# Mixing the receptance inputs ahead of their projection in a recurrent layer with routed experts, with three smaller changes at the kernel's start

## The chip, the core and the metric

The kernel runs on one core of a Trainium2 chip. The metric is the time of one execution on the device, in microseconds (us); lower is better. The core has five engines that run their own instruction streams in order and meet at semaphores: TensorE (PE in the profile; its weight loads are PEld), VectorE (DVE), ScalarE (ACT), GpSimd (POOL) and SyncE (SP, which issues most transfers).

## The reference

For 16 sequences of 512 tokens with 128 channels, the rows are normalized and go two ways, which meet in a gated residual.

```python
xn = layernorm(x)                                   # (16, 512, 128)

# recurrent part: 16 heads of 8 channels
xx = shift_by_one_token(xn) - xn                    # first token: zeros come in
xr, xk, xv = (xn + xx * maa for maa in (maa_r, maa_k, maa_v))
r, k, v = xr @ Wr.T + br, xk @ Wk.T + bk, xv @ Wv.T + bv
# per head, chunk by chunk, with a decaying 8x8 state:
#   y = (r k^T * decay mask) v + (r @ state) * decay;  state = decay * state + (k * decay)^T v
s = y @ Wo.T + bo

# experts: 8 routed (top 2 of a softmax) and one shared, of width 512
probs = softmax(xn @ gate.T);  top_v, top_i = top_k(probs, 2)
routed = sum over the two of top_v * (silu(xn @ w1[e]) * (xn @ w3[e])) @ w2[e]
shared = sum over 8 slices n of (silu(xn @ w1s[n]) * (xn @ w3s[n])) @ w2s[n] / 8
out = x + s * silu(0.5 * shared + 0.5 * routed)
```

So `xr` equals `xn * (1 - maa_r) + shifted(xn) * maa_r`, and the projection of it is the same as two projections of `xn` and of `shifted(xn)` with weights scaled by channel.

## The kernel before

Numbers are held as two 16-bit halves (`xh`, `xl` for the normalized rows, `wh`, `wl` for the expert weights, `wph`, `wpl` for the projections), and a product is three matmuls: high by high, low by high, high by low. Everything is written by hand, engine by engine: a Python function per engine lists its instructions in order, and each wait names a semaphore.

**Start.** Rows are loaded sequence by sequence. VectorE takes the statistics (`dve_stats`), ScalarE the square root (`act_std`), VectorE reciprocal and shift (`dve_norm`), and the four tiles of a sequence are normalized by GpSimd (three, `pool_norm`) and by ScalarE or VectorE in turn. TensorE transposes them (`pe_flip`), ScalarE makes `xh`, TensorE subtracts it, ScalarE makes `xl` (`act_rest`), and TensorE computes the routing logits (`pe_gate`). The constants of the decay are four exponentials on ScalarE (`act_decays`), ahead of the first square root. The halves are transposed back by transfers into a staging buffer of `PAIRS` = 2 slots and stored as rows (`sp_pair`, `sp_pair_out`), from which routed tokens are gathered later. SP issues these in one program with the loads of the expert weights (`sp_weights`), so each waits for those ahead of it.

**Expert loop.** 206 steps (`NS`), one for each 128 columns of the hidden width of a unit of 512 tokens (or two for each unit of 256). In step `i`, TensorE does the up projection of step `i` (`pe_up`, six matmuls of 512 columns, lines 1565 to 1567) and then the down projection of step `i - LAG` with `LAG` = 3 (`pe_down`, lines 1592 to 1594). ScalarE takes Silu (`act_up`, line 808), VectorE multiplies (`dve_up`, line 1239, into one of two buffers), ScalarE casts the product to its high half (`act_split`, line 812), VectorE subtracts for the low half (`dve_split`, line 1243). `pe_up(i)` waits for the product of step `i - 2`. The first 24 steps (`EXACT`) multiply in 32 bits and have no split. Beside these steps the engines do the routing (`dve_choose` to `dve_dest`, steps 0 to 24), the splitting of expert weights into halves (`act_split_w`, `dve_split_w`, up to step 29), one-hot matmuls that sort the tokens (`pe_hot`, from `HOT_FIRST`), the softmax of the routing (`act_route` at step 26, `dve_gates` at step 29), and late constants (steps 72 to 92).

**Projection parts.** Receptance and key projections are done inside the expert loop, in 32 parts of 512 tokens: receptance parts 0 to 15, then key parts 16 to 31, one every fourth step from step 75 (`PART_STEP`). A part is six matmuls at the end of a TensorE step (`pe_part`, line 1613): three for the unshifted and three for the shifted columns, with weights scaled by channel. One step later ScalarE adds the bias (`act_part`, line 844), one more step later VectorE multiplies by the decay (`dve_part`, line 1253), and SP stores both.

**Last stage.** Sixteen units of the recurrence proper, with the values projected in place, and the gated output.

## Time and profile before

| | |
|---|---|
| three timed runs | 693.02, 693.06, 696.84 us (median 693.06) |
| the profiled execution | 697.17 us on the device, of which 694.9 us from the first instruction to the last |
| mean granted clock of TensorE in it | 0.982 of full speed |
| busy | TensorE 645.7 us, VectorE 519.8, ScalarE 465.4, GpSimd 436.7 |

A row of a timeline has the start, the duration, the engine, the line of the kernel, the operation, `out<-in` by the program's names with the size, and in brackets the idle time ahead of it with what ended that. Durations of one engine overlap a little with those of the next instruction, so a pace is read from start to start.

### The profile page before, as it was taken

The page shows a single profiled execution, that of the slowest core. Times are in us where ns is not written, and L with a number is a line of the kernel's source. Part 1 is how long each engine was busy: PE and PEld are TensorE (multiplying, and loading weights), DVE is VectorE, ACT ScalarE, POOL GpSimd, SP SyncE. Part 2 cuts the span into 40 slices and gives each one's busy share as a digit, 9 for nine tenths or more (in the row PEclk, how much of TensorE's full clock was granted, in tenths as well). Part 3 has the DMA queues.
Part 4 walks back from the last instruction along what each step waited for, and adds up shares of the span by engine and source line. Part 5 has one row for each costly group of instructions (what it writes and reads, how often), then busy time and mean ns, then how long its engine had stood idle before and what let it go on. Part 6 is the DMA issues. An engine that isn't in the chain of part 4 may idle for free.

```text
span 694.9 us, 21777 instructions
## 1 busy us (share of the span) xinstructions
PE 645.7 (93%) x8298; PEld 445.4 (64%) x8298; DVE 519.8 (75%) x989; ACT 465.4 (67%) x913; POOL 436.7 (63%) x493
## 2 busy tenths in 40 slices
PE   1889899799999999999999999999997899999993
PEld 1646576566666666666666667887885677777772
DVE  5979898766667786666666666666664899999996
ACT  4864696766666666666666666566665788888872
POOL 4820002657777777776776767676655588888783
PEclk9999999999999999999999999999998999999997
DMA  8946757523233445555443545454735577777752
GB/s 241 190 109 172 137 137 187 117 67 76 67 86 75 126 123 140 160 142 130 126 127 117 141 131 156 116 142 120 119 110 164 157 224 209 234 231 238 213 166 62
DMA packets 145175, 100.50 MB, mean 145 GB/s; under 512 B 67442, under 2 KB 121844, under 8 KB 145076
## 3 DMA queue, kind: packets, MB, share of 16 engines
q1 hardware_dynamic: 135988, 80.47, 43.4%
q0 software_dynamic: 9088, 18.63, 10.7%
q8 instruction: 71, 1.16, 0.7%
q14 instruction: 28, 0.23, 0.1%
HBM read 51.08 MB, written 34.47 MB: 123 GB/s over the span
## 4 chain that ended last, share of the span: by engine, by line
PE 70%; DVE 12%; ACT 7%; POOL 4%; issue 3%; DMA 3%; SPq 0%; POOLq 0%; DVEq 0%; ACTq 0%
PE banks L1565 11%; PE banks L1567 11%; PE banks L1566 11%; PE banks L1613 6%; PE banks L1592 5%; PE banks L1593 5%; PE banks L1594 5%; PE banks L1638 3%; PE banks L1689 3%; PE banks L1709 3%; DVE hidden L1239 2%; POOL hidden L706 2%; ACT rows L850 2%; PE banks L1631 2%; DVE ffn L1017 1%
## 5 line engine op out<-in xcount | busy, mean ns | idle before, releaser
L670 POOL DMA_INDIRECT srows<-normed_rows,source x142 | 142.4, 1003 | 130.8 <-DMA normed_rows<-srows 76.9
L1243 DVE TENSOR_TENSOR hidden<-hidden 128x512 f16<-128x512 f32 x182 | 125.9, 691 | 116.6 <-ACT hidden L812 114.5
L812 ACT CAST hidden<-hidden 128x512 f16<-128x512 f32 x182 | 112.4, 618 | 127.1 <-DVE hidden L1239 126.3
L1239 DVE TENSOR_TENSOR hidden<-hidden,banks 128x512 f32<-128x512 f32 x206 | 140.3, 681 | 22.2 <-ACT hidden L808 22.2
L808 ACT ACTIVATE hidden<-banks 128x512 f32<-128x512 f32 x206 | 122.4, 594 | 38.8 <-PE banks L1567 38.6
L1592 PE MATMUL banks<-wwords,hidden 128*128 (+1 forms) x728 | 132.0, 220 | 1.5 <-DVE hidden L1243 1.4
L1593 PE MATMUL banks<-wwords,hidden 128*128 (+1 forms) x728 | 131.8, 219 | 0.0
L1594 PE MATMUL banks<-wwords,hidden 128*128 (+1 forms) x728 | 131.8, 219 | 0.0
L1565 PE MATMUL banks<-sx,wwords 128*128 128x512 f16 (+1 forms) x368 | 121.6, 330 | 0.9 <-DVE hidden L1239 0.7
L1567 PE MATMUL banks<-sx,wwords 128*128 128x512 f16 (+1 forms) x368 | 121.6, 330 | 0.0
L1566 PE MATMUL banks<-sx,wwords 128*128 128x512 f16 (+1 forms) x368 | 121.5, 330 | 0.0
L680 POOL DMA_INDIRECT expert_rows<-ybuf,dest x72 | 75.9, 1055 | 41.4 <-issue 19.5
L680 POOL DMA_INDIRECT expert_rows<-rows,dest x70 | 72.7, 1038 | 26.6 <-issue 19.2
L1592 PEld LDWEIGHTS banks<-wwords,hidden 128*128 128x128 f16 x728 | 71.4, 98 | 18.8 <-issue 2.0
L1324 DVE TENSOR_TENSOR wwords<-banks,wmat 128x1024 f32<-128x1024 f32 x64 | 75.3, 1218 | 10.2 <-PE banks L1689 9.9
L1593 PEld LDWEIGHTS banks<-wwords,hidden 128*128 128x128 f16 x728 | 71.4, 98 | 17.0 <-issue 0.3
L1594 PEld LDWEIGHTS banks<-wwords,hidden 128*128 128x128 f16 x728 | 71.4, 98 | 0.0
L1342 DVE SCALAR_TENSOR_TENSOR hidden<-banks,cst,hidden 128x256 f32<-128x256 f32 x128 | 61.5, 481 | 3.7 <-PE banks L1709 0.8
L1565 PE MATMUL banks<-xh,wwords 128*128 128x512 f16 x128 | 50.1, 391 | 6.7 <-DVE hidden L1239 6.5
L1567 PEld LDWEIGHTS banks<-sx,wwords 128*128 x368 | 35.9, 98 | 25.5
L1566 PE MATMUL banks<-xl,wwords 128*128 128x512 f16 x128 | 50.2, 393 | 0.0
L1567 PE MATMUL banks<-xh,wwords 128*128 128x512 f16 x128 | 50.0, 391 | 0.0
(215 smaller groups left out, 1322.4 us busy)
## 6 DMA issues: line engine op xcount, KB each, us to landing
rows<-x SPq DMA_DIRECT2D x32, 256.0 KB, 4.9
rows<-expert_rows SPq DMA_DIRECT2D x32, 256.0 KB, 3.8
normed_rows<-srows SPq DMA_DIRECT2D x16, 256.0 KB, 2.5
r_rows<-rows SPq DMA_DIRECT2D x16, 256.0 KB, 2.5
rd_rows<-rows SPq DMA_DIRECT2D x16, 256.0 KB, 2.4
stage<-r_rows SPq DMA_DIRECT2D x16, 256.0 KB, 3.8
k_rows<-rows SPq DMA_DIRECT2D x16, 256.0 KB, 2.3
kd_rows<-rows SPq DMA_DIRECT2D x16, 256.0 KB, 2.2
```

The source lines that it names most:

```text
L670: G.indirect_dma_start(srows[:, q % NXB, t, :, :].rearrange("p h d -> p (h d)"), None, rows_in, bass.IndirectOffsetOnAxis(source[:, at:at ...
L680: G.indirect_dma_start(rows_out, bass.IndirectOffsetOnAxis(dest[:, at:at + 1], 0), ring_of(q)[:, t, :], None).then_inc(sem[f"y_stored{q % ...
L808: A.activation(sg[:, i % 2, :], psum[2 * (i % 2)][:, :], ACT.Silu, scale=1.0 / SW).then_inc(sem["silu"], 1)
L812: A.copy(guh[:, i % 4, :], gu[:, i % 2, :]).then_inc(sem["gu_hi"], 1)
L1239: V.tensor_tensor(exact_gu[i % 4] if exact(i) else gu[:, i % 2, :], sg[:, i % 2, :], psum[2 * (i % 2) + 1][:, :], ALU.mult).then_inc(sem[" ...
L1243: V.tensor_tensor(gul[:, i % 4, :], gu[:, i % 2, :], guh[:, i % 4, :], ALU.subtract).then_inc(sem["gu_lo"], 1)
L1565: T.matmul(o, a, mh, start=True, stop=False)
L1566: T.matmul(o, a, ml, start=False, stop=False)
L1567: k = T.matmul(o, b, mh, start=False, stop=True)
L1592: T.matmul(o, guh[:, i % 4, s], a, start=(j == 0 and n == 0), stop=False)
L1593: T.matmul(o, guh[:, i % 4, s], b, start=False, stop=False)
L1594: k = T.matmul(o, gul[:, i % 4, s], a, start=False, stop=last)
```

## The change

Four things are changed.

1. Each receptance part is mixed before it is projected: VectorE adds the halves of 129 columns of four sequences to 32-bit values (`dve_xsum`), ScalarE multiplies the shifted columns by `maa_r` (`act_previous`), VectorE adds the unshifted columns times `1 - maa_r` (`dve_mix`), ScalarE casts the high half (`act_mix_high`), VectorE subtracts for the low half (`dve_mix_low`), and `pe_part` does three matmuls with unscaled weights. The five operations ahead of the part and the two behind it lie in different steps, from five steps before it to two steps after. Receptance parts come every sixth step from step 40, key parts every fourth from step 134.
2. The routing exponential is taken at the start, ahead of the expert loop, of all logits into a buffer of its own (`exps`); the second choice's value is picked from it by a product and a sum in `dve_gates`, which moves from step 29 to step 24. Four instead of two steps of the choice lie ahead of the loop, and the steps of the routing come one step sooner. `act_decays` moves from ahead of the normalization to behind it.
3. Square root, reciprocal and shift are done for two sequences at once, but for the last two.
4. The staging buffer has a third slot, in a part of `hidden` that the 32-bit steps leave free.

At the end of the loop SP issues two loads of the last stage (`sp_kd(1)`, `sp_rd(1)`) and one of receptance ahead of the first load of expert rows.

```diff
...
         srows = sb("srows", [P, NXB, TPU, 2, P], F16)
-        PAIRS = NXB * TPU // TPS
+        PAIRS = NXB * TPU // TPS + 1
         pairs = srows[:, :, :, :, :].rearrange("p q t h d -> p (q t) h d").rearrange("p (s t) h d -> p s t h d", t=TPS)
+
+        def pair_slot(s):
+            return spare_pair if s == PAIRS - 1 else pairs[:, s, :, :, :]
+
...
         exact_gu = [hidden[:, at * WIDE:(at + 1) * WIDE] for at in (4, 3, 7, 5)]
-        w2full = sb("w2full", [P, WIDTH])
+        w2_xsum = sb("w2_xsum", [P, 4 * (P + 1)])
+        w2full = w2_xsum[:, 0:WIDTH]
+        xsum = w2_xsum[:, :].rearrange("p (b i) -> p b i", b=4)
+        exps = hidden[:, 6 * WIDE:7 * WIDE].rearrange("p (t e) -> p t e", e=EXPERTS)
+        spare_pair = hidden[:, 2 * WIDE:3 * WIDE].bitcast(F16).rearrange("p (t h d) -> p t h d", t=TPS, h=2)
         RRING = 4
...
+
+        take = carve(stage[:, :, :].rearrange("p a b -> p (a b)"))
+        mixed = take([P, 512])
+        mix_hi, mix_lo = [take([P, 512], F16) for i in range(2)]
...
-        HOT_FIRST, HOT_SLOTS, HOT_LAG = 13, 9, 2
+        HOT_FIRST, HOT_SLOTS, HOT_LAG = 12, 9, 2
...
+        NORMS = [range(b, b + 2) for b in range(0, nb - 2, 2)] + [range(b, b + 1) for b in range(nb - 2, nb)]
...
-        ROUTE_AT = 6
+        ROUTE_AT = 5
...
         R_PARTS, PARTS = NA, 2 * NA
-        PART_STEP = 75
+        R_STEP, R_EVERY = 40, 6
+        K_STEP, K_EVERY = 134, 4
...
         def part_at(i):
-            n, r = divmod(i - PART_STEP, 4)
-            return n if r == 0 and 0 <= n < PARTS else None
+            n, r = divmod(i - R_STEP, R_EVERY)
+            if r == 0 and 0 <= n < R_PARTS:
+                return n
+            n, r = divmod(i - K_STEP, K_EVERY)
+            return R_PARTS + n if r == 0 and 0 <= n < PARTS - R_PARTS else None
+
+        def mixed_at(i):
+            n = part_at(i)
+            return n if n is not None and n < R_PARTS else None
...
                         sp_k(u)
-            sp_kd(0)
-            sp_rd(0)
+            for u in range(2):
+                sp_kd(u)
+                sp_rd(u)
+            sp_r(RRING - 1)
             sp_moe(0)
-            sp_r(RRING - 1)
-            sp_kd(1)
-            sp_rd(1)
             sp_moe(1)
...
             def act_route():
-                A.wait_ge(sem["route"], ROUTE_CHOSEN)
-                A.activation(ta[:, :, :], ta[:, :, :], ACT.Exp, scale=1.0 / SW).then_inc(sem["exps"], 1)
-                A.activation(top[1][:, :], top[1][:, :], ACT.Exp, scale=1.0 / SW).then_inc(sem["exps"], 1)
+                A.wait_ge(sem["route"], 2)
+                A.activation(exps[:, :, :], ta[:, :, :], ACT.Exp, scale=1.0 / SW).then_inc(sem["exps"], 1)
...
+            def act_previous(n):
+                A.wait_ge(sem["xsum"], n + 1)
+                if n == 0:
+                    A.wait_ge(sem["w_lo"], 3 * (EXPERTS + 1))
+                    A.wait_ge(sem["mix_in"], 48)
+                else:
+                    A.wait_ge(sem["mix_lo"], n)
+                A.mul(mixed[:, :].rearrange("p (b i) -> p b i", b=4), xsum[:, :, 0:P], mx[:, 0:1]).then_inc(sem["mix_prev"], 1)
+
+            def act_mix_high(n):
+                A.wait_ge(sem["mixed"], n + 1)
+                if n >= 1:
+                    A.wait_ge(sem["part"], n)
+                A.copy(mix_hi[:, :], mixed[:, :]).then_inc(sem["mix_hi"], 1)
+
...
             act_minus_one()
+            for n in range(len(NORMS) + 2):
+                if n < len(NORMS):
+                    act_std(n)
+                if 1 <= n <= len(NORMS) and NORMS[n - 1].start % 2 == 0:
+                    act_norm(NORMS[n - 1].start)
+                for b in NORMS[n - 2] if n >= 2 else ():
+                    act_flip(b)
+                    if b >= 1:
+                        act_rest(b - 1)
+                if n >= len(NORMS) - 1:
+                    act_split_w(0, n - len(NORMS) + 1)
+            act_rest(nb - 1)
             act_decays()
+            act_route()
             for i in range(NS + LAG):
...
                         act_part(part_at(i - 1))
+                    if mixed_at(i + 2) is not None:
+                        act_mix_high(mixed_at(i + 2))
                     if not exact(i):
                         act_split(i)
+                    if mixed_at(i + 4) is not None:
+                        act_previous(mixed_at(i + 4))
                     if y is not None and filled:
...
                         act_down(steps[y][0])
-                if i == 26:
-                    act_route()
             for u in range(-2, NA + 3):
...
-                V.wait_ge(sem["exps"], 2)
-                V.tensor_reduce(zsum[:, :], ta[:, :, :], AX, ALU.add).then_inc(sem["gate_step"], 1)
-                V.wait_ge(sem["gate_step"], 1)
+                V.wait_ge(sem["exps"], 1)
+                V.tensor_reduce(zsum[:, :], exps[:, :, :], AX, ALU.add).then_inc(sem["gate_step"], 1)
+                V.tensor_tensor(marked[:, :, :], exps[:, :, :], oh[1][:, :, :], ALU.mult).then_inc(sem["gate_step"], 1)
+                V.wait_ge(sem["gate_step"], 2)
+                V.tensor_reduce(top[1][:, :], marked[:, :, :], AX, ALU.add).then_inc(sem["gate_step"], 1)
                 V.reciprocal(zsum[:, :], zsum[:, :]).then_inc(sem["gate_step"], 1)
-                V.wait_ge(sem["gate_step"], 2)
+                V.wait_ge(sem["gate_step"], 4)
                 V.tensor_scalar(zsum[:, :], zsum[:, :], 0.5 / SW / SW, None, ALU.mult).then_inc(sem["gates"], 1)
...
                     low_done(V, i - 2)
+                if i == EXACT:
+                    V.wait_ge(sem[f"pair_out{PAIRS - 1}"], 16 * len(range(PAIRS - 1, nb, PAIRS)))
                 V.tensor_tensor(exact_gu[i % 4] if exact(i) else gu[:, i % 2, :], sg[:, i % 2, :], psum[2 * (i % 2) + 1][:, :], ALU.mult).then_inc(sem["gated"], 1)
...
+
+            def dve_xsum(u):
+                tt, g = where(u)
+                if u == 0:
+                    V.wait_ge(sem["x_lo"], nb)
+                    V.wait_ge(sem["zero_cols"], 2 * nb)
+                    V.wait_ge(sem["down"], EXACT_UNITS)
+                else:
+                    V.wait_ge(sem["mixed"], u)
+                    V.wait_ge(sem["mix_prev"], u)
+                h, l = [a[:, 4 * g * XS:4 * (g + 1) * XS].rearrange("p (b s) -> p b s", s=XS)[:, :, 1 + tt * P:2 + (tt + 1) * P]
+                        for a in (xh, xl)]
+                V.tensor_tensor(xsum[:, :, :], h, l, ALU.add).then_inc(sem["xsum"], 1)
+
+            def dve_mix(n):
+                V.wait_ge(sem["mix_prev"], n + 1)
+                if n == 0:
+                    V.wait_ge(sem["mixes"], 1)
+                m = mixed[:, :].rearrange("p (b i) -> p b i", b=4)
+                V.scalar_tensor_tensor(m, xsum[:, :, 1:P + 1], omx[:, 0:1], m, ALU.mult, ALU.add).then_inc(sem["mixed"], 1)
+
+            def dve_mix_low(n):
+                V.wait_ge(sem["mix_hi"], n + 1)
+                if n >= 1:
+                    V.wait_ge(sem["part"], n)
+                V.tensor_tensor(mix_lo[:, :], mixed[:, :], mix_hi[:, :], ALU.subtract).then_inc(sem["mix_lo"], 1)
...
             dve_r_weights(1)
-            dve_choose(0)
-            dve_choose(1)
+            for step in range(4):
+                dve_choose(step)
...
+                if i == EXACT:
+                    dve_gates()
                 if i == 29:
-                    dve_gates()
+                    dve_r_weights(2)
...
                     dve_split(i)
+                if mixed_at(i + 5) is not None:
+                    dve_xsum(mixed_at(i + 5))
+                if mixed_at(i + 3) is not None:
+                    dve_mix(mixed_at(i + 3))
+                if mixed_at(i + 1) is not None:
+                    dve_mix_low(mixed_at(i + 1))
                 if part_at(i - 2) is not None:
                     dve_part(part_at(i - 2))
...
                 if n == 0:
-                    T.wait_ge(sem["mixes"], 6)
-                    T.wait_ge(sem["zero_cols"], 2 * nb)
+                    T.wait_ge(sem["mixes"], 5)
                     T.wait_ge(sem["source"], 1)
...
                     T.wait_ge(sem["part_out"], n)
+                if n < R_PARTS:
+                    T.wait_ge(sem["mix_lo"], n + 1)
+                    T.matmul(psum[7], wph[:, 0, :], mix_hi[:, :], start=True, stop=False)
+                    T.matmul(psum[7], wph[:, 0, :], mix_lo[:, :], start=False, stop=False)
+                    T.matmul(psum[7], wpl[:, 0, :], mix_hi[:, :], start=False, stop=True).then_inc(sem["part"], 1)
+                    return
                 if n == R_PARTS:
                     T.wait_ge(sem["aconst"], 12)
+                    T.wait_ge(sem["zero_cols"], 2 * nb)
                 i = 0
...
```

## Rows read from the trace of the kernel before

**Rows 1.** The page, first part: busy time, share of the span, instructions of each engine.

```profile
PE 645.7 (93%) x8298; PEld 445.4 (64%) x8298; DVE 519.8 (75%) x989; ACT 465.4 (67%) x913; POOL 436.7 (63%) x493
```

**Rows 2.** Busy time by stretch, in the expert stage; then granted clock, DMA share, GB/s.

```profile
core 0: us, PE busy (x) PEld busy (x) DVE busy (x) ACT busy (x) POOL busy (x), PEclk, DMA share, GB/s
170.00:250.00 80.00, 80.00 (x718) 50.39 (x717) 57.35 (x95) 50.61 (x91) 61.87 (x60) 1.00 0.33 89
```

**Rows 3.** Chain that ended last: first and last of 32 projection parts.

```profile
222.22 1.32 PE banks L1613 x6
...
507.57 1.32 PE banks L1613 x6
```

**Rows 4.** Timeline of TensorE: a part, a step's first matmul, the next step's.

```profile
240.41 0.38 PE L1613 MATMUL banks<-xh,wph 128*128 128x512 f16 x1
...
241.73 0.38 PE L1565 MATMUL banks<-sx,wwords 128*128 128x512 f16 x1
...
243.70 0.38 PE L1565 MATMUL banks<-sx,wwords 128*128 128x512 f16 x1
```

**Rows 5.** Timeline of VectorE: the products of two steps without other operations.

```profile
139.94 0.68 DVE L1239 TENSOR_TENSOR hidden<-hidden,banks 128x512 f32<-128x512 f32 x1
...
141.91 0.68 DVE L1239 TENSOR_TENSOR hidden<-hidden,banks 128x512 f32<-128x512 f32 x1
```

**Rows 6.** Timeline of VectorE: a step with a part's decay, up to the next product.

```profile
245.87 0.68 DVE L1239 TENSOR_TENSOR hidden<-hidden,banks 128x512 f32<-128x512 f32 x1
247.23 0.69 DVE L1243 TENSOR_TENSOR hidden<-hidden 128x512 f16<-128x512 f32 x1 [0.68 <-ACT hidden L812]
247.84 0.69 DVE L1253 TENSOR_TENSOR rows<-rows,wb 128x512 f32<-128x512 f32 x1
248.45 0.68 DVE L1239 TENSOR_TENSOR hidden<-hidden,banks 128x512 f32<-128x512 f32 x1
```

**Rows 7.** Timeline of ScalarE: Silu and cast of the same step.

```profile
245.19 0.60 ACT L808 ACTIVATE hidden<-banks 128x512 f32<-128x512 f32 x1
246.58 0.62 ACT L812 CAST hidden<-hidden 128x512 f16<-128x512 f32 x1 [0.79 <-issue]
```

**Rows 8.** Timeline of VectorE in the normalization: reciprocal (shift follows), next statistics.

```profile
24.58 0.14 DVE L1024 RECIPROCAL ffn<-ffn 128x4 f32<-128x4 f32 x1
...
24.84 0.86 DVE L1017 BATCH_NORM_STATS2 ffn<-rows 128x6 f32<-128x128 f32 x4
```

**Rows 9.** Timeline of GpSimd in the normalization: six tiles, and the last six.

```profile
28.31 2.83 POOL L659 TENSOR_SCALAR rows<-rows,ffn 128x128 f32<-128x128 f32 x6 [0.46 <-DVE ffn L1026]
31.61 2.83 POOL L659 TENSOR_SCALAR rows<-rows,ffn 128x128 f32<-128x128 f32 x6 [0.46 <-DVE ffn L1026]
```

**Rows 10.** Timeline of ScalarE: the decays, the square root's table, the loop's first Silu.

```profile
8.11 1.06 ACT L860 ACTIVATE wmat<-wwords 128x1024 f32<-128x1024 f32 x1 [2.22 <-POOL wwords L654]
...
9.76 1.28 ACT L771 ACT_TABLE_LOAD   x1
...
44.01 0.60 ACT L808 ACTIVATE hidden<-banks 128x512 f32<-128x512 f32 x1 [1.82 <-PE banks L1567]
```

**Rows 11.** Timeline of VectorE: the product of step 27, behind the routing exponentials.

```profile
125.72 0.69 DVE L1239 TENSOR_TENSOR hidden<-hidden,banks 128x512 f32<-128x512 f32 x1 [2.49 <-ACT hidden L808]
```

**Rows 12.** Timeline of ScalarE: the weight split that waited longest for its load.

```profile
82.69 0.63 ACT L799 ACTIVATE wwords<-stage 128x512 f16<-128x512 f32 x1 [2.19 <-DMA stage<-w2e]
```

**Rows 13.** Waits of SP's queue, 0 to 140 us: total, times, longest.

```profile
SPq L488 <- DMA normed_rows<-srows: 24.0, 14, 3.9
```

**Rows 14.** Timeline of TensorE: matmuls behind its idle times of over 1.5 us.

```profile
84.71 1.75 PE L1517 MATMUL banks<-rows 128*128 128x142 f16 x12 [1.67 <-DVE rows L1177]
...
126.47 0.48 PE L1565 MATMUL banks<-xh,wwords 128*128 128x512 f16 x1 [4.25 <-DVE hidden L1239]
...
547.31 0.21 PE L1669 MATMUL banks<-wwords,rows 64*64 64x64 f32 x1 [2.03 <-issue]
```

**Rows 15.** Busy time and granted clock by stretch, behind two of these.

```profile
86.00:87.00 1.00, 1.00 (x6) 0.49 (x5) 1.00 (x2) 1.00 (x2) 0.00 (x0) 0.50 0.66 131
...
548.00:549.00 1.00, 1.00 (x34) 0.59 (x19) 0.34 (x1) 1.00 (x5) 0.34 (x1) 1.00 0.06 16
```

More of the change, by code:

```diff
@@ L223, in build @@
         w32r = early([P, P])
-        ws32r = early([P, 2, P])
+        ws32r = early([P, P])
         wk = sb("wk", [P, Q])
@@ L397, in halves, with norm_of, norm_tiles @@
             return i - EXACT + 1
-        FIRST_SPLIT = 14
+        NORMS = [range(b, b + 2) for b in range(0, nb - 2, 2)] + [range(b, b + 1) for b in range(nb - 2, nb)]
+        def norm_of(b):
+            return next(n for n, bs in enumerate(NORMS) if b in bs)
+        def norm_tiles(n):
+            return slice(NORMS[n].start * TPS, NORMS[n].stop * TPS)
         def normed(engine, b):
@@ L489, in sp_pair @@
                 for h, half in enumerate((xh, xl)):
[L490 removed]
+                    nc.sync.dma_start(pair_slot(s)[:, :, h, :], half[:, b * XS + 2:(b + 1) * XS],
                                       transpose=True).then_inc(sem[f"pair_in{s}"], 16)
@@ L656, in pool_norm @@
             def pool_norm(b):
-                G.wait_ge(sem["shift"], b + 1)
+                G.wait_ge(sem["shift"], norm_of(b) + 1)
                 for t in range(b * TPS + 1, (b + 1) * TPS):
@@ L685, in pool_state0 @@
                 G.wait_ge(sem["w_lo"], 3 * (EXPERTS + 1))
+                G.wait_ge(sem["part"], R_PARTS)
                 G.memset(st[0], 0.0).then_inc(sem["ready"], 1)
@@ L777, in act_norm @@
             def act_norm(b):
-                A.wait_ge(sem["shift"], b + 1)
+                A.wait_ge(sem["shift"], norm_of(b) + 1)
                 t = b * TPS
@@ L1020, in dve_stats, with dve_norm @@
                     V.bn_aggr(mv[:, t, :], stats[:, t, :]).then_inc(sem["mv"], 1)
-            def dve_norm(b):
-                T4 = slice(b * TPS, (b + 1) * TPS)
-                V.wait_ge(sem["std"], b + 1)
-                V.reciprocal(rstd[:, T4], std[:, T4]).then_inc(sem["rstd"], 1)
-                V.wait_ge(sem["rstd"], b + 1)
-                V.scalar_tensor_tensor(shift[:, T4], mv[:, T4, 0], -1.0, rstd[:, T4], ALU.mult, ALU.mult).then_inc(sem["shift"], 1)
+            def dve_norm(n):
+                some = norm_tiles(n)
+                V.wait_ge(sem["std"], n + 1)
+                V.reciprocal(rstd[:, some], std[:, some]).then_inc(sem["rstd"], 1)
+                V.wait_ge(sem["rstd"], n + 1)
+                V.scalar_tensor_tensor(shift[:, some], mv[:, some, 0], -1.0, rstd[:, some], ALU.mult, ALU.mult).then_inc(sem["shift"], 1)
+                b = NORMS[n].stop - 1
                 if b % 2 == 1:
                     t = b * TPS
-                    V.wait_ge(sem["shift"], b + 1)
+                    V.wait_ge(sem["shift"], n + 1)
                     V.tensor_scalar(rows[:, t, :], rows[:, t, :], rstd[:, t:t + 1], shift[:, t:t + 1],
@@ L1379, in dve_program @@
             dve_rates()
-            for b in range(1, nb + 1):
-                if b < nb:
-                    dve_stats(b)
-                dve_norm(b - 1)
+            for n in range(len(NORMS) + 1):
+                for b in NORMS[n] if n < len(NORMS) else ():
+                    if b >= 1:
+                        dve_stats(b)
+                if n >= 1:
+                    dve_norm(n - 1)
             for part in range(3):
```

68 lines of the change are left out of this document (28 added, 40 removed).

## The prediction

> **What bounds the kernel now.** The page's first part comes first: TensorE is busy in 93% of the span, VectorE in 75%, ScalarE in 67% [rows 1]. Cut into stages, the expert stage has TensorE busy all the time and VectorE for 57.35 of 80 us [rows 2]. From the two views alone TensorE is the bound and VectorE has room, so I went on to the timelines, to see where VectorE's idle time lies within one step of the expert loop.
>
> A TensorE step (up projection of one step, down projection of the step three before) lasts 1.97 us from first matmul to first matmul, and a projection part of six matmuls adds 1.32 [rows 4]. A part comes every fourth step, and the parts stand (507.57 - 222.22) / 31 = 9.20 us apart [rows 3], which is 4 x 1.97 + 1.32: TensorE paces this stage.
>
> VectorE does two operations a step, the gating product (line 1239) and the low half (line 1243). Between them ScalarE makes the high half (line 812), and VectorE waits. In a step with nothing else the products are also 1.97 us apart [rows 5]: product to low half 1.36 (its own 0.68, the cast's 0.62, two hand-overs [rows 6, 7]), low half to next product 0.61. Its idle time is that one hole of 0.68 us in each step, *between* the two operations. Something that stands in the program behind the low half can't fall into it. The row of line 1253 shows this: behind the low half it puts the next product 2.58 us after the last [rows 6], 0.61 more, the hole kept. So per four steps VectorE needs 3 x 1.97 + 2.58 = 8.49 of 9.20 us, and per plain step as much as TensorE. That margin of 0.7 us in four steps, not the quarter of the span on the page, is what the change can use.
>
> **The change, part by part.**
>
> *The mixing, TensorE's side.* Sixteen receptance parts go from six matmuls to three: 16 x 0.66 = 10.6 us less of TensorE, now at steps 40, 46, ... 130. The sixteen key parts keep six matmuls and four steps, at 134 to 194.
>
> *The mixing, VectorE's side.* Each receptance part gets three new VectorE operations (sum of both halves, mix, low half of the mix) in three different steps, all issued behind that step's low half, and the old decay operation lies in a fourth. The trace has none of the three. Two are like lines 1239 and 1243 in shape and type, so 0.61 each. The sum reads 16-bit halves and writes 32 bits: at most 0.61, at least half of it if 16-bit inputs pass at double rate, which takes 0.3 x 16 = 5 us off. I take 0.61, as line 1253 has the same output. (The Trainium skill, VectorE: DVE Perf Modes, section What auto-detection actually checks, has the doubled rate only where every tensor is 16-bit; by that 0.61 stands.) Six steps then need 2 x 1.97 + 4 x 2.58 = 14.26 us of VectorE, against 6 x 1.97 + 0.66 = 12.48 of TensorE. VectorE becomes the bound.
>
> *The added wait.* TensorE's part at the end of step 40 waits for the low mix, which VectorE issues last in step 39. Call t the start of VectorE's product of step 39. Its low half starts at t + 1.36, the low mix at 1.97, and that ends at 2.66. TensorE takes it up 0.06 later (product of 125.72 ending at 126.41, matmul at 126.47 [rows 11, 14]) and is through three matmuls at 3.38. Only then comes what is queued behind, the up projection of step 41: 1.49 from its first matmul to Silu (243.70 to 245.19 [rows 4, 7]), 0.68 from Silu to the product [rows 6, 7], so VectorE's product of step 41 can start at t + 5.55. VectorE by itself would be there at 2.58 + 1.97 = 4.55. One more us a part is lost: a period of 15.26 us. It can't be lower than 14.26, nor does anything else in it come later: ScalarE's two new operations lie where ScalarE waits (idle 0.79 ahead of its cast [rows 7]), 0.6 us each, in steps of their own.
>
> *Sum of this stage*, from part time to part time. Before: 35 plain steps from step 40 to 75 (69.0), 31 periods (285.4), the last part's 1.32: 355.7 up to step 199. After: first wait 1.0, 15 periods (228.9), 0.66 + 4 steps to the first key part (8.5), 15 x 9.20 (138.0), 1.32 + 5 steps (11.2): 387.6. **+31.9 us.**
>
> *Paired norms, and decays moved behind them.* VectorE sets the pace of the normalization: GpSimd waits 0.46 for it in each pair and does two sequences in 3.29 us, 2.83 of it work [rows 9]. A pair saves one reciprocal and shift, 0.26 [rows 8], seven times 1.8 us, and GpSimd's 2.83 isn't reached. The front doesn't gain: the square root comes earlier without the decays (8.11 to 9.76 [rows 10]), but the first pair now waits for two more sequences' statistics. At the end ScalarE gets, ahead of the first Silu, an exponential table (1.28), the decays (1.65) and the routing exponential (0.6, as the cast of that shape [rows 7]). It now waits 1.82 there [rows 10], so about 1.7 stays uncovered less what VectorE has done meanwhile (two routing steps more, 1.2). Net -1 (0 to -3).
>
> *Early routing exponentials.* Two table loads and the exponentials leave step 26, where VectorE waited 2.49 [rows 11] and TensorE 4.25 [rows 14]. VectorE is next: the gates move to step 24 and have two operations of 128x512 more, 1.2 us, ahead of the weight splits. Net -1.3 (+1 to -2.5).
>
> *Third staging slot.* SP waited 24 us in 14 places for a free slot [rows 13], with the expert weights queued behind; one such load reached ScalarE 2.19 late [rows 12]. That goes; VectorE's own hot-matrix work is next. -1.3 (0 to -2.2). The new waits here (VectorE's at step 24 for that slot, GpSimd's before the first state for the last receptance part) have been met long before. What moves in SP's queue at the end, and key parts that end five steps sooner, gain nothing: TensorE's first transfer there keeps its place and still waits for the last down projection.
>
> *Total* +31.9 - 3.6 = **+28.3 us**. Against the profiled execution (697.17, span 694.9) that is 725 and a span of 723; the median before is 4.1 us lower, so 693.06 + 28 = **721**.
>
> **Rivals.** (1) *VectorE takes the mixing in its idle time; faster.* The stage's sums speak for it: 22.65 of 80 us idle, and the mixing needs 48 x 0.61 = 29 us in 96 steps of 1.97, some 190. Then TensorE paces on, minus 10.6, minus 3.6: 679. It decides at one point, whether products stay 1.97 us apart in steps with a mixing operation; line 1253's 2.58 speaks against it. (The Trainium skill, Perfetto Trace Analysis, section Identifying the Most-Contended Engine, has occupancy as a fair measure for Vector and would send work from TensorE to it; by that rule this rival is the forecast. It is not mine, because the row shows the idle time in a place that the program's order can't reach.)
>
> (2) *VectorE's floor alone.* If TensorE had the low mix in time, periods are 14.26, 16 us less in all: 705. For it: a step of shift between VectorE and TensorE that I misjudge. Against: each link of the 5.55 is a row.
>
> (3) *TensorE's clock falls.* TensorE now idles 15.26 - 12.48 = 2.8 us a period, some 2 in one piece. After 1.67 us idle the granted clock was 0.50, the 1.2 GHz level, a little later; after 2.03 us at the start of the last stage it stayed at 1.00 [rows 14, 15]. If a fall covers the up projection behind each part, its six matmuls take 1.3 us more (twice the 1.32 of six [rows 4]), on the loop just described, 16 times: 742. In some periods only, it is a few us.
>
> **How the numbers follow.** The forecast case 0.65, at 721, by itself 711 to 730 (early stages 0 to -8 instead of -3.6, the sum at half its price, a clock that falls in a third of the periods). Rival 2, 0.12. Rival 3 in most periods, 0.15. Rival 1, 0.06, and 0.02 for something between it and no change. The range 704 to 738 takes in rival 2 and the lower half of rival 3, and leaves out some 0.15. A measurement of this kernel tells about 1% from no change. Only rival 1 is faster by over 1% (0.06); 0.04 within 1%; slower 0.90.
>
> **What the profile after would show.** Right: in the stretch of the receptance parts TensorE busy for some 82 to 88% instead of all, parts 15 us apart instead of 9.2, ahead of each part's first matmul a wait of about 2 us for VectorE's low mix; VectorE's products 2.58 us apart in four of six steps, its holes still 0.68 and no wait for Silu but in one step of six; key parts 9.2 us apart as before. The table loads at step 26 gone, weight splits no longer late. Wrong: parts 12.5 us apart (rival 1) or 14.3 (rival 2), the granted clock at 0.5 for part of each period (rival 3). What would break the sum otherwise: early stages that gain more than 8 us.

## The result, and the profile after

The changed kernel takes 734.37 us (median of 10 runs, 730.43 to 737.74) where the kernel before, beside it on the same chips, takes 694.43 (10 runs, 692.61 to 698.23): a ratio of 1.0563, 95% interval 1.0533 to 1.0594, some 40 us slower. The profiled execution took 735.88 us, with a span of 734.0. The forecast was 721, 704 to 738.

The page's first part of the changed kernel, which answers to [rows 1]:

```profile
PE 645.8 (88%) x8250; PEld 442.8 (60%) x8250; DVE 550.3 (75%) x1024; ACT 482.5 (66%) x936; POOL 435.8 (59%) x493
```

48 matmuls fewer, 35 operations of VectorE more, and no share moves by more than 5 points. The page alone doesn't say where 39 us of span went. The stretch of [rows 2], and three single microseconds, each soon after a wait of TensorE (columns as in [rows 2]):

```profile
170.00:250.00 80.00, 67.19 (x568) 40.29 (x567) 54.79 (x84) 47.33 (x83) 49.77 (x48) 0.98 0.42 103
246.00:247.00 1.00, 1.00 (x3) 0.30 (x2) 1.00 (x2) 0.62 (x1) 0.48 (x1) 0.50 0.33 62
281.00:282.00 1.00, 1.00 (x7) 0.49 (x5) 0.19 (x1) 0.10 (x1) 0.77 (x1) 0.50 0.19 66
216.00:217.00 1.00, 1.00 (x15) 0.84 (x14) 0.14 (x1) 0.55 (x2) 0.99 (x1) 1.00 0.20 66
```

TensorE was busy all the time there and is now busy for 67.19 of 80 us (84%); VectorE is *less* busy than before, 54.79 against 57.35, though it has more to do in each step. So both wait for something. TensorE's waits from 130 to 565 us (in total, times, longest):

```profile
PE banks L1694 <- DVE stage L1331: 29.6, 16, 2.6
PE banks L1651 <- DVE hidden L1289: 9.3, 17, 0.7
PE banks L1651 <- DMA sx<-srows: 3.1, 4, 1.5
```

Line 1694 is the receptance part's first matmul, line 1331 VectorE's low mix: a wait in each of the 16 parts. One period of VectorE, which answers to [rows 5, 6] (1289 is the product, 1293 the low half, 1318 the sum, 1303 the decays, 1325 the mix, 1331 the low mix):

```profile
201.74 0.69 DVE L1289 TENSOR_TENSOR hidden<-hidden,banks 128x512 f32<-128x512 f32 x1 [0.95 <-ACT hidden L834]
203.11 0.69 DVE L1293 TENSOR_TENSOR hidden<-hidden 128x512 f16<-128x512 f32 x1 [0.68 <-ACT hidden L838]
203.72 0.69 DVE L1318 TENSOR_TENSOR w_xsum<-xh,xl 128x516 f32<-128x516 f16 x1
204.32 0.68 DVE L1289 TENSOR_TENSOR hidden<-hidden,banks 128x512 f32<-128x512 f32 x1
...
206.90 0.68 DVE L1289 TENSOR_TENSOR hidden<-hidden,banks 128x512 f32<-128x512 f32 x1
...
208.87 0.74 DVE L1325 SCALAR_TENSOR_TENSOR stage<-w_xsum,omx,stage 128x512 f32<-128x512 f32 x1
209.53 0.68 DVE L1289 TENSOR_TENSOR hidden<-hidden,banks 128x512 f32<-128x512 f32 x1
...
211.51 0.68 DVE L1289 TENSOR_TENSOR hidden<-hidden,banks 128x512 f32<-128x512 f32 x1
...
213.48 0.68 DVE L1331 TENSOR_TENSOR stage<-stage 128x512 f16<-128x512 f32 x1
214.08 0.68 DVE L1289 TENSOR_TENSOR hidden<-hidden,banks 128x512 f32<-128x512 f32 x1
...
217.08 0.69 DVE L1289 TENSOR_TENSOR hidden<-hidden,banks 128x512 f32<-128x512 f32 x1 [0.94 <-ACT hidden L834]
```

The steps are 2.58, 2.58, 2.63, 1.98, 2.57 and 3.00 us long, 15.34 in all. The hole of 0.68 ahead of the low half stands untouched, and each operation behind the low half adds its 0.6. The last step is longer still: it waits 0.94 for Silu, which comes late because TensorE took the part first. TensorE's and ScalarE's side of that hand-over:

```profile
214.31 0.38 PE L1694 MATMUL banks<-stage,wph 128*128 128x512 f16 x1 [1.65 <-DVE stage L1331]
...
214.96 0.38 PE L1651 MATMUL banks<-sx,wwords 128*128 128x512 f16 x1
...
216.45 0.60 ACT L834 ACTIVATE hidden<-banks 128x512 f32<-128x512 f32 x1 [1.04 <-PE banks L1653]
```

The key parts, six matmuls as before, are 9.18 us apart by the chain, as in [rows 3]:

```profile
396.05 1.32 PE banks L1705 x6
...
405.23 1.32 PE banks L1705 x6
```

How far the changed kernel lies behind, by the start of VectorE's product of the same step in both timelines:

| stretch of steps | behind by (us) |
|---|---|
| up to 35 | -3.45 |
| 35 to 40, the first part's mixing | +2.40 |
| 40 to 71 | +18.53 |
| 71 to 101, beside the late constants | +13.40 |
| 101 to 131 | +7.92 |
| 131 to 160, key parts | -0.68 |
| 160 to 205 | +1.99 |

From step 75 on the kernel before has parts too, so a period of 15.34 costs less against it there.

### The profile page after: what moved, and what is told of

It is laid out like the page before. It is cut to its first block, busy times and chain, and to the rows that moved or that the text cites. A ratio compares the mean times of both kernels' runs of the same rounds, so it can differ in the third digit from the quotient of the medians.

```text
span 734.0 us, 21818 instructions
## 1 busy us (share of the span) xinstructions
PE 645.8 (88%) x8250; PEld 442.8 (60%) x8250; DVE 550.3 (75%) x1024; ACT 482.5 (66%) x936; POOL 435.8 (59%) x493
## 4 chain that ended last, share of the span: by engine, by line
PE 42%; DVE 22%; ACT 14%; issue 10%; DMA 5%; POOL 4%; SPq 1%; DVEq 0%; POOLq 0%; ACTq 0%
DVE hidden L1289 7%; ACT hidden L838 7%; PE banks L1651 6%; PE banks L1653 5%; PE banks L1652 5%; PE banks L1730 3%; PE banks L1781 3%; DMA sx<-srows 2%; PE banks L1801 2%; PE banks L1705 2%; POOL hidden L733 2%; ACT hidden L834 2%; PE banks L1678 2%; PE banks L1679 2%; DVE rows L1303 2%
## 5 line engine op out<-in xcount | busy, mean ns | idle before, releaser
L696 POOL DMA_INDIRECT srows<-normed_rows,source x142 | 145.2, 1023 | 142.7 <-DVE source L1246 73.9
L706 POOL DMA_INDIRECT expert_rows<-ybuf,dest x72 | 73.6, 1023 | 68.8 <-ACT ybuf L858 38.7
L1651 PE MATMUL banks<-xh,wwords 128*128 128x512 f16 x128 | 50.8, 397 | 9.8 <-DVE hidden L1289 9.6
L1651 PEld LDWEIGHTS banks<-sx,wwords 128*128 x368 | 35.9, 98 | 33.8 <-issue 17.4
L1653 PEld LDWEIGHTS banks<-sx,wwords 128*128 x368 | 36.1, 98 | 26.1 <-issue 1.0
```

The lines of the kernel that those rows point to most:

```text
L696: G.indirect_dma_start(srows[:, q % NXB, t, :, :].rearrange("p h d -> p (h d)"), None, rows_in, bass.IndirectOffsetOnAxis(source[:, at:at ...
L706: G.indirect_dma_start(rows_out, bass.IndirectOffsetOnAxis(dest[:, at:at + 1], 0), ring_of(q)[:, t, :], None).then_inc(sem[f"y_stored{q % ...
L1651: T.matmul(o, a, mh, start=True, stop=False)
L1653: k = T.matmul(o, b, mh, start=False, stop=True)
```

## The experiments

My theory: VectorE is in lockstep with ScalarE (product, cast, low half), and only an operation that stands *between* product and low half can use its idle time. The rivals: the hand-over to TensorE alone; the work itself, wherever it stands; the other three edits.

**1. Each mixing operation a step earlier.** The low mix is then there before TensorE needs it; what VectorE does is the same.

```diff
-                if mixed_at(i + 1) is not None:
-                    dve_mix_low(mixed_at(i + 1))
+                if mixed_at(i + 2) is not None:
+                    dve_mix_low(mixed_at(i + 2))
...
```

(so for all five operations.) Expected:

> The five mixing operations are each issued one step earlier, so that the low mix lies in the step before the last ahead of its part; all else as changed. My theory (VectorE's floor in the order of the program, plus a hand-over from the low mix to TensorE that costs about one us a part): the hand-over goes, the floor stays. Parts 14.3 us apart instead of 15.35, TensorE's wait ahead of a part's first matmul gone, 16 x 1.1 = 17 us less: about 717. Rival (the added amount of VectorE work alone sets the pace, the hand-over is hidden): nothing moves, 734.

Measured: 726.62 us (725.76 to 727.64), ratio 1.0448, 1.0387 to 1.0509. The steps of 3.00 are gone, but the time fell by 8 us and not by 17. VectorE's and then ScalarE's rows of a step in this run show what came next:

```profile
185.72 0.68 DVE L1289 TENSOR_TENSOR hidden<-hidden,banks 128x512 f32<-128x512 f32 x1
187.08 0.69 DVE L1293 TENSOR_TENSOR hidden<-hidden 128x512 f16<-128x512 f32 x1 [0.68 <-ACT hidden L838]
188.18 0.69 DVE L1289 TENSOR_TENSOR hidden<-hidden,banks 128x512 f32<-128x512 f32 x1 [0.42 <-ACT hidden L834]
```

```profile
186.95 0.72 ACT L879 ACTIVATE stage<-w_xsum,mx 128x512 f32<-128x512 f32 x1
187.58 0.57 ACT L834 ACTIVATE hidden<-banks 128x512 f32<-128x512 f32 x1
```

ScalarE's product of the previous tokens (line 879) stands behind its cast and pushes the next Silu back, so a step without any operation of VectorE's behind the low half takes 2.46. In the changed kernel that product stands in the step of the decays; the edit takes it out of there, and puts the mix into that step instead (3.25, for two operations). The period is 14.81 (product of 185.72 to that of 200.53), not 14.3. The hand-over was part of the loss, and the floor of VectorE the larger one.

**2. The same operations in the hole.** The one difference from the changed kernel: VectorE's mixing and decay operations are issued ahead of the low half of their step.

```diff
-                if not exact(i):
-                    dve_split(i)
                 if mixed_at(i + 5) is not None:
                     dve_xsum(mixed_at(i + 5))
...
                 if part_at(i - 2) is not None:
                     dve_part(part_at(i - 2))
+                if not exact(i):
+                    dve_split(i)
```

> The three mixing operations and the decay operation of VectorE are issued ahead of the step's low half instead of behind it, where VectorE waits 0.68 us for ScalarE's cast; same operations, same number. My theory (the place in the program decides): each falls into the hole, products stay 1.97 us apart, TensorE paces the stage, parts 12.5 us apart, the 16 x 0.66 us of TensorE come back: 683 to 686, faster than the kernel before by over 1%. Rival (the amount of VectorE work or its traffic decides): period of 14.3 us or more as before, 715 to 734.

Measured: 690.25 us (688.44 to 692.09, 10 runs), ratio to the kernel before 0.9917, 0.9890 to 0.9944. Two moved lines take back 44 us. VectorE's rows of two steps, with decays and with a mix:

```profile
181.16 0.68 DVE L1289 TENSOR_TENSOR hidden<-hidden,banks 128x512 f32<-128x512 f32 x1
181.76 0.69 DVE L1303 TENSOR_TENSOR rows<-rows,wb 128x512 f32<-128x512 f32 x1
182.53 0.69 DVE L1293 TENSOR_TENSOR hidden<-hidden 128x512 f16<-128x512 f32 x1
183.64 0.69 DVE L1289 TENSOR_TENSOR hidden<-hidden,banks 128x512 f32<-128x512 f32 x1 [0.41 <-ACT hidden L834]
184.24 0.74 DVE L1325 SCALAR_TENSOR_TENSOR stage<-w_xsum,omx,stage 128x512 f32<-128x512 f32 x1
185.01 0.69 DVE L1293 TENSOR_TENSOR hidden<-hidden 128x512 f16<-128x512 f32 x1
185.62 0.68 DVE L1289 TENSOR_TENSOR hidden<-hidden,banks 128x512 f32<-128x512 f32 x1
```

The low half no longer waits in these steps, and the step with the mix takes 1.98. The time is 4 to 7 us above what I expected: the 0.41 ahead of one product is again ScalarE's product of the previous tokens, and the period is 12.62 against TensorE's 12.48. That is some 2 us in all; 2 more go in one step, where ScalarE waits 2.10 us for a store of expert rows (at 303.12), and most of the rest in the steps of the late constants. The result also shows rival 1 of the prediction possible: not through the idle share, but through the place.

**3. The other three edits without the mixing** (the changed kernel with the parts of the kernel before: six matmuls, every fourth step from 75).

```diff
-        R_STEP, R_EVERY = 40, 6
-        K_STEP, K_EVERY = 134, 4
+        PART_STEP = 75
...
-                if mixed_at(i + 5) is not None:
-                    dve_xsum(mixed_at(i + 5))
...
```

> The changed kernel with receptance parts as before (six matmuls, every fourth step from step 75, no mixing); early exponentials, paired norms, third slot and the transfer order stay. My theory: all of the loss is the mixing's, the other edits gain the 3.5 us that the trace shows at step 30: 690 to 692. Rival (the other edits cost as well, later on, in transfers or the last stage): 694 or more.

Measured: 695.43 us (693.13 to 697.93, 10 runs), ratio 1.0000, 0.9973 to 1.0027: nothing, where I had 3.6 us. The wait that the third slot was to end has ended and another has grown, by the waits of SP's queue from 0 to 140 us ([rows 13] before):

```profile
SPq L501 <- DVE wwords L1059: 28.7, 6, 10.8
```

SP waits 28.7 us for VectorE to free the buffer of 32-bit expert weights, where it waited 24.0 for a staging slot and 6.1 for that buffer. ScalarE's weight splits still wait for their loads, 3.26 us at the longest (2.19 in [rows 12]). TensorE's wait of 4.25 ([rows 14]) is gone, but there are two others: 3.79, two steps earlier, and 2.29, behind the late split. From step 24 to step 35 the products take 30.2 us, 30.6 before.

```profile
118.47 0.39 PE L1593 MATMUL banks<-xh,wwords 128*128 128x512 f16 x1 [3.79 <-DVE hidden L1263]
...
125.79 1.15 ACT L818 ACTIVATE wwords<-stage 128x512 f16<-128x512 f32 x2 [3.26 <-DMA stage<-w2e]
```

The wait of 3.79 is for the product of step 25, at 117.73. VectorE is busy without a break from the product of step 24, at 112.46: the gates that now stand there take until 115.93, and two weight splits and the low half follow.

**4. The mixing alone** (the kernel before with the mixing and its steps, without the other three edits).

```diff
-        PART_STEP = 75
+        R_STEP, R_EVERY = 40, 6
+        K_STEP, K_EVERY = 134, 4
...
+                if mixed_at(i + 5) is not None:
+                    dve_xsum(mixed_at(i + 5))
...
```

> The kernel before with the mixing and its part times alone. My theory: the loss between step 35 and step 131 as in the trace, 41 us, without the 3.5 us of the early stages: 734 to 738. Rival (part of the loss comes from the other edits): under 730.

Measured: 734.84 us (733.23 to 738.94), ratio 1.0574, 1.0503 to 1.0646. The whole loss is the mixing's. Its profiled execution is 2.0 us ahead of the kernel before's at step 30 although nothing is changed up to there, so of the -3.45 in the table above most is what two executions differ by. The loss lies where it lies in the changed kernel, but for one period: steps 76 to 82 take 15.34 us here and 17.00 there.

**5. ScalarE's part in its own hole too** (experiment 2, with line 879's product ahead of the cast).

```diff
+                    if mixed_at(i + 4) is not None:
+                        act_previous(mixed_at(i + 4))
                     if not exact(i):
                         act_split(i)
-                    if mixed_at(i + 4) is not None:
-                        act_previous(mixed_at(i + 4))
```

> As the run with VectorE's mixing in its hole (690.25 us), but ScalarE too issues its part of the mixing (the products of the previous tokens' mix) between Silu and the cast to half precision, where it would idle for VectorE's product, and no longer behind the cast, where it delayed the next Silu by some 0.4 us. Theory (each engine has a hole in the step, and what is issued elsewhere is paid for in full): the period of six steps falls from 12.62 to 12.2 to 12.5 us, by 0.15 to 0.4 in each of 16 parts, so 684 to 688 us, and the step that follows the previous product is 1.97 and no longer 2.48. Rival (the remaining step of 2.48 is VectorE's four operations in a period, wherever ScalarE's stand): the period stays at 12.6 and the time at 690 within 2.

Measured: 687.04 us (686.36 to 689.37), ratio 0.9877, 0.9849 to 0.9905, which overlaps with experiment 2's interval. The wait of 0.41 ahead of a product is gone, but another is in its place: in a step in which ScalarE also evicts a down projection, Silu, the eviction and line 879's product stand ahead of the cast, and VectorE's low half waits 0.49.

```profile
182.81 0.72 DVE L1293 TENSOR_TENSOR hidden<-hidden 128x512 f16<-128x512 f32 x1 [0.49 <-ACT hidden L838]
```

Whether this edit gains by itself stays open.

**6. The key parts mixed too** (experiment 5, all 32 parts of three matmuls, every fifth step from 40, with bias and decay one step later).

```diff
+        PART_STEP, PART_EVERY = 40, 5
...
-                if n < R_PARTS:
-                    T.wait_ge(sem["mix_lo"], n + 1)
...
+                T.wait_ge(sem["mix_lo"], n + 1)
+                T.matmul(psum[7], wph[:, proj, :], mix_hi[:, :], start=True, stop=False)
+                T.matmul(psum[7], wph[:, proj, :], mix_lo[:, :], start=False, stop=False)
+                T.matmul(psum[7], wpl[:, proj, :], mix_hi[:, :], start=False, stop=True).then_inc(sem["part"], 1)
```

> As the run before it in this set, with the key parts too projected from mixed inputs (three matmuls in place of six), and all 32 parts five steps apart from step 40 on. Theory (mixing in the holes costs VectorE and ScalarE nothing until the holes are full; TensorE is then the bound): TensorE's five steps of 1.97 and a part of 0.66 make a period of 10.5, so 335 to 340 us for the 160 steps that took 353 with receptance alone mixed; less 10 to 15 us, 674 to 680. Five steps offer five holes, of which four are taken on VectorE, one of them with an operation of 0.74 in a hole of 0.68. Rival (four mixing operations in five steps are more than the lockstep of the two engines bears, as in the change): each costs its 0.61 again, a period of 11.8 and more, 376 us and more for the stretch, 710 us or slower.

Measured: 683.84 us (680.80 to 684.59), ratio 0.9818, 0.9789 to 0.9847, the fastest of all and outside experiment 5's interval, but above the 674 to 680 that I expected. The period is the 10.5 forecast in most places (products of steps 40 to 65: 52.48 for five); late constants (12.1 at step 70) and the end of the stage (12.7 at step 195) take back some of it. The stretch of [rows 2]:

```profile
170.00:250.00 80.00, 77.50 (x682) 48.20 (x681) 71.36 (x116) 59.41 (x105) 61.59 (x58) 1.00 0.51 128
```

VectorE is busy for 71.36 of 80 us, and TensorE idles for 2.5. In the changed kernel VectorE was busy for 54.79, and TensorE idled for 12.8.

**7 and 8. The kernel before with its decay operation two and three times,** without any mixing: the suspected cost by itself.

```diff
+                for again in range(2):
+                    V.tensor_tensor(dbuf[:, n % 2, :].rearrange("p (a i) -> p a i", i=Q),
+                                    rbuf[:, n % 2, :].rearrange("p (a i) -> p a i", i=Q),
+                                    rep_mid(w[:, :], WIDE // Q), ALU.mult).then_inc(sem["again"], 1)
+                    V.wait_ge(sem["again"], 2 * n + again + 1)
```

(`range(1)` for two.)

> The kernel before, with VectorE's decay operation of each of the 32 parts issued twice (the second waits for the first; the result is the same). Theory (an operation issued behind the low half isn't hidden by VectorE's idle time but lengthens its chain of product, cast and low half, which has a margin of only 9.20 - 8.49 = 0.7 us in the four steps of a part): one more operation of 0.70 just fills the margin, so 695 to 698 us. Rival (VectorE is idle for over a quarter of the span, so some 0.7 us per part more changes nothing): 695.

> The kernel before, with VectorE's decay operation of each of the 32 parts issued three times (each waits for the one before; the result is the same). Theory (chain of VectorE with a margin of 0.7 us in four steps): two more operations, 1.4 us, overdraw it by about 0.7 us in each of 32 parts: 16 to 24 us more, 711 to 719 us, and a part every 9.7 to 9.9 us in place of 9.20. Rival (idle time of VectorE takes them: 57 of 80 us busy before, 1.4 us more in 9.2 leaves it under 90%): 695 to 698 us.

Measured: 702.35 us (700.80 to 704.95), ratio 1.0096, 1.0064 to 1.0128, for two; 725.11 (722.91 to 728.07), ratio 1.0430, 1.0391 to 1.0469, for three; both lie above what I expected. The second copy costs 6.6 us and the third 22.8 more, 0.71 in each of 32 parts: its full price. With two, products four steps apart are 9.22 or 9.23 us apart in 24 of 31 periods: the margin is just used up, as 8.49 + 0.72 = 9.21 says. Most of the 6.6 is, in the profiled execution, one place from step 159 on, where TensorE waits 3.42 us for gathered rows; why it does so in this run isn't settled. With three the longest such wait is 0.67, so the periods measure the third copy better: 9.95 against 9.23. With three, VectorE's rows of a part (1254 is the two copies, 1258 the last):

```profile
406.54 0.68 DVE L1239 TENSOR_TENSOR hidden<-hidden,banks 128x512 f32<-128x512 f32 x1
407.90 0.69 DVE L1243 TENSOR_TENSOR hidden<-hidden 128x512 f16<-128x512 f32 x1 [0.68 <-ACT hidden L812]
408.51 1.41 DVE L1254 TENSOR_TENSOR rows<-rows,wk 128x512 f32<-128x512 f32 x2
409.96 0.69 DVE L1258 TENSOR_TENSOR rows<-rows,wk 128x512 f32<-128x512 f32 x1
410.57 0.68 DVE L1239 TENSOR_TENSOR hidden<-hidden,banks 128x512 f32<-128x512 f32 x1
```

A step of 4.03, and a period of 9.95, with the hole of 0.68 left empty ahead of the low half.

**9 and 10. The decay operation in the hole, once and three times.** Experiment 9 moves the one operation of the kernel before ahead of the low half of its step; experiment 10 does the three of experiment 8 in the holes of three consecutive steps.

```diff
-                if not exact(i):
-                    dve_split(i)
-                if part_at(i - 2) is not None:
-                    dve_part(part_at(i - 2))
+                for again in range(3):
+                    if part_at(i - 2 - again) is not None:
+                        dve_part(part_at(i - 2 - again), again)
+                if not exact(i):
+                    dve_split(i)
...
-                n = part_at(i - 3)
+                n = part_at(i - 5)
```

(the last lines are SP's step for the store.)

> The kernel before, with VectorE's decay operation of each part issued once, as there, but ahead of the low half of its step (in the hole behind the product) and no longer behind it. Theory: TensorE sets the period of 9.20 in the kernel before, VectorE's chain of 8.49 has a margin, so a longer margin buys nothing in the steady stretch: 693 to 695 us; a gain of 1 to 2 us at most where VectorE's late constants use up the margin (step 71 to 100). Rival (the lockstep bounds the kernel before already): the period falls below 9.20 and the time by 5 us and more.

> The same three decay operations of each part as in the run with three decays (725.11 us; the result is the same), each waiting for the one before, but issued in the holes of three consecutive steps, each ahead of its step's low half, where that run issued all three behind one low half. The sum of VectorE's work is the same. Theory (the place in the order costs, not the work): the 29 us are gone, 693 to 698 us, a part every 9.20 again, and VectorE waits 0.1 or nothing ahead of the three low halves in place of 0.68. Rival (the work itself costs, some 1.4 us in each of 32 parts that VectorE can't give): 715 to 725.

Measured: 693.48 us (692.48 to 694.90, 12 runs), ratio 0.9980, 0.9960 to 1.0000, for one; 693.29 (691.03 to 696.95, 12 runs), ratio 0.9974, 0.9951 to 0.9998, for three. The 29 us of experiment 8 are gone, with all of its work kept. VectorE's rows of two of the three steps:

```profile
391.54 0.68 DVE L1239 TENSOR_TENSOR hidden<-hidden,banks 128x512 f32<-128x512 f32 x1
392.14 0.70 DVE L1255 TENSOR_TENSOR rows<-rows,wk 128x512 f32<-128x512 f32 x1
392.90 0.69 DVE L1243 TENSOR_TENSOR hidden<-hidden 128x512 f16<-128x512 f32 x1
393.51 0.68 DVE L1239 TENSOR_TENSOR hidden<-hidden,banks 128x512 f32<-128x512 f32 x1
394.11 0.69 DVE L1255 TENSOR_TENSOR rows<-rows,wk 128x512 f32<-128x512 f32 x1
```

And the page's first part, of experiment 8 and then of experiment 10:

```profile
PE 651.4 (90%) x8298; PEld 441.7 (61%) x8298; DVE 561.0 (78%) x1053; ACT 456.4 (63%) x913; POOL 438.4 (61%) x493
```

```profile
PE 642.8 (93%) x8298; PEld 444.0 (64%) x8298; DVE 557.8 (81%) x1053; ACT 467.2 (68%) x913; POOL 439.0 (63%) x493
```

The same instructions on every engine, 561.0 and 557.8 us of VectorE, and 32 us between the times. With this pair the rival that the work itself costs falls. The pair alone would leave another, three operations in one step instead of three steps; experiment 2 settles that, as each of its operations keeps its step and only its place within the step changes. By the Trainium skill (PSUM — Partial Sum Buffer, section Engine vs sequencer instructions) VectorE's and ScalarE's queues are strictly first in, first out. The rows agree: in experiment 8 the copies stand behind the low half, and the hole of 0.68 ahead of it stays empty.

## Why the prediction was right, and where it was not

*VectorE's lockstep* (a step of 1.97 becomes 2.58 with an operation behind the low half): right. The steps of 2.58 are in the trace, and experiments 2, 8 and 10 show that the place makes the price. The sum of the 16-bit halves took 0.60 to the next product, as line 1253 did; the mix, which I had put at 0.61 like the others, took 0.66.

*The hand-over* (the next product but one at t + 5.55): right. With t = 211.51 it came at 217.08, t + 5.57, and the period was 15.34 where 15.26 was forecast. But "nor does anything else in it come later" held for a reason that I didn't give. ScalarE's product of the previous tokens (line 879), which I had called free, stands behind the cast and delays Silu; in the changed kernel it stands in the step of the decays, which hold VectorE up for longer:

```profile
205.56 0.72 ACT L879 ACTIVATE stage<-w_xsum,mx 128x512 f32<-128x512 f32 x1
...
206.30 0.68 DVE L1303 TENSOR_TENSOR rows<-rows,wb 128x512 f32<-128x512 f32 x1
```

Experiment 1 moves it into a step with nothing of VectorE's behind the low half, and there it costs 0.49 (2.46 against 1.97). Without that the period there would be 14.3, as I had expected.

*The stage's +31.9* was too small. From step 40 to step 205 the table has 18.53 + 13.40 + 7.92 - 0.68 + 1.99 = 41.2. Of the 9.3 between, 4.7 are steps 71 to 101 (five periods of 15.26, less the 67.6 us of the kernel before, would be +8.7). There the clock rival came true in two parts of the sixteen, at the waits of 2.09 and 2.57 us:

```profile
245.79 0.59 PE L1694 MATMUL banks<-stage,wph 128*128 128x512 f16 x1 [2.09 <-DVE stage L1331]
...
278.85 0.38 PE L1694 MATMUL banks<-stage,wph 128*128 128x512 f16 x1 [2.57 <-DVE stage L1331]
```

Behind them the granted clock was 0.50 (1.2 GHz), from 246 to 247 and from 281 to 282 us; behind the wait of 1.65 at 214.31 it stayed at 1.00 (2.4 GHz). VectorE's late constants lie in these steps too (an operation of 1.22 us at 246.16). Experiment 4 has the same operations in these steps and tells the two apart. Its wait at the part of 245.79 was as long, and the clock stayed at 1.00:

```profile
247.19 0.38 PE L1675 MATMUL banks<-stage,wph 128*128 128x512 f16 x1 [2.07 <-DVE stage L1316]
```

```profile
248.00:249.00 1.00, 1.00 (x6) 0.47 (x5) 1.00 (x2) 0.29 (x1) 0.00 (x0) 1.00 0.00 0
```

The period behind it is 15.34 there and 17.00 in the changed kernel, so the first fall cost 1.66 us. The second came in both (16.39 each) and cost at most 1.05. The two periods with late constants and no fall are 16.13 and 16.06, another 1.5 over 15.34. Steps 160 to 205 are the other place: they hold one key part fewer than before, 1.32 us less by the forecast, and fall back by 1.99 instead, with waits for gathered rows (3.1 us in all above). The rest is spread.

*Left out* was the mixing of the first part ahead of step 40: +2.40 in steps 35 to 40, VectorE's three operations behind low halves and line 879's product, which has no decays beside it yet (a step of 2.47).

*The other edits' -3.6* (norms -1, exponentials -1.3, third slot -1.3) was wrong: 0, with an interval of 1.9 us to either side (0.9973 to 1.0027 of 695). In the slot's term the step that failed is "That goes; VectorE's own hot-matrix work is next", with the latter as a mere remainder: behind the staging slot stood another buffer, and SP's wait moved to it nearly whole (6.1 to 28.7 us, for 24.0 saved). In the exponentials' term it is the price of the gates: moved to step 24, they make the next product late, and TensorE waits 3.79 where 4.25 was saved. Why the norms' -1 doesn't show wasn't tried.

*Rivals.* VectorE's floor alone (705) and the clock in most periods (742) didn't come. The time by itself is nearer to 742 than to 721; what speaks against that rival is the clock's own row, with a fall behind two parts of sixteen, one of which cost 1.66 us where I had 1.3. That VectorE takes the mixing in its idle time (679) is refuted for the order as changed; in experiments 2, 5 and 6, where the order lets it, the time goes that way. The Trainium skill (Perfetto Trace Analysis, section Identifying the Most-Contended Engine) would judge VectorE by its occupancy; here 75% held TensorE up and 85% (579.3 of 678.9 us, experiment 6) hardly did, so the measurement decides against the share as a measure of room. For TensorE the same section of the Trainium skill goes by the work done against the peak and by the busy share of weight loads, 64% in [rows 1], and not by the 93% of the matmuls; that it would send work from TensorE to VectorE is my reading, not its sentence.

The total, 721 against 734, is the right mechanism with three terms missed: the stage (9.3), the first part (2.4) and a gain that wasn't there (3.6). 734 lies outside the 711 to 730 that the forecast case had by itself. It lies in the stated range because the range was stretched towards the clock rival, and the clock has at most 2.7 us of the miss; to that extent the hit is luck.

## What to carry to other kernels

An engine that idles between two operations of its own that depend on another engine has room only at that place in its program: issue extra work right behind the first of the two, one operation per hole that fits it, and here it cost nothing (693.29 us with three decay operations in holes); issued behind the second it lengthens the engine's chain by its full length, and once the chain's margin is used up that is lost time, however idle the page shows the engine. Before moving work from a bound engine to an idle one, write down the other engine's chain for one step and read its margin from the period, then do the same for each engine that the moved work passes. A wait that is removed from a queue can be worth nothing if the next buffer in that queue isn't free either.

## What the runs showed of the hardware that was not expected

Idle times of TensorE of nearly the same length had different effects. In the changed kernel the granted clock fell to 0.50 behind waits of 2.09 and 2.57 us and stayed at 1.00 behind the other fourteen, of 1.65 to 1.90. In experiment 4 it stayed at 1.00 behind a wait of 2.07 at the place of the 2.09. Before, it fell behind 1.67 and stayed behind 2.03 [rows 14, 15]. The length of a single wait doesn't tell.
